# Batch norm between attention layers: turned groups kept in PSUM, statistics on VectorE

**Profiler page.** One profiled execution on the slowest core, in us unless ns is written; L12 is line 12 of the kernel. 1 busy time (PEld: TensorE's weight loads), 2 busy tenths in 40 slices (PEclk: granted clock), 3 DMA queues, 4 the chain that ended last, 5 costly groups with the idle time before them and its releaser, 6 DMA issues.

```text
span 8423.3 us, 124315 instructions
## 1 busy us (share of the span) xinstructions
PE 5549.1 (66%) x35700; PEld 4942.3 (59%) x35700; DVE 3931.2 (47%) x13695; ACT 3368.8 (40%) x12586; POOL 4633.3 (55%) x4868
## 2 busy tenths in 40 slices
PE   7445555577777667777746766765666675767676
PEld 5333333566667566677646666664666664666665
DVE  4222222366666566665644444452444443444445
ACT  2222221366666456666623333332333332333333
POOL 2555554366666356666426666626666653666562
PEclk9999999899998888888868888887888886888887
DMA  2110010344444234444313333323333332333332
GB/s 56 22 25 24 23 24 19 100 106 103 106 104 106 65 104 121 124 120 118 94 52 108 107 108 109 108 79 93 108 107 108 107 106 67 109 107 107 106 108 64
DMA packets 489685, 743.91 MB, mean 88 GB/s; under 512 B 219285, under 2 KB 351865, under 8 KB 487973
## 3 DMA queue, kind: packets, MB, share of 16 engines
q1 hardware_dynamic: 307764, 423.98, 16.2%
q0 software_dynamic: 180928, 305.59, 15.1%
q10 hardware_dynamic: 320, 6.40, 0.3%
HBM read 636.97 MB, written 97.83 MB: 87 GB/s over the span
## 4 chain that ended last, share of the span: by engine, by line
PE 18%; issue 13%; another core or an unknown queue 13%; DVE 12%; ACT 5%; DVEq 3%; POOL 0%; ACTq 0%; DMA 0%
DVE AR L1956 5%; PE PS L1368 4%; PE PS L1382 3%; PE PS L1259 2%; PE PS L1283 2%; PE PS L1280 2%; PE PS L1380 2%; DVEq L505 1%; ACT AR L1040 1%; DVE AR L1877 1%; PE PS L1393 1%; DVEq L1956 1%; ACT AR L936 1%; ACT AR L1029 1%
## 5 line engine op out<-in xcount | busy, mean ns | idle before, releaser
L577 POOL DMA_INDIRECT AR<-gtab_d,AR x2436 | 2308.9, 948 | 1523.0 <-issue 625.1
L569 POOL DMA_INDIRECT AR<-ptab_d,AR x1624 | 1545.9, 952 | 1006.0 <-issue 397.3
L1040 ACT ACTIVATE AR<-PS,AR 128x512 f32<-128x512 f32 x609 | 418.5, 687 | 2511.7 <-PE PS L1382 1218.6
L1368 PE MATMUL PS<-AR 128*112 128x132 f32 x4872 | 927.9, 331 | 688.9 <-DVE AR L1956 665.3
L1956 DVE TENSOR_TENSOR AR<-AR,PS 112x132 f32 x2436 | 696.0, 286 | 1191.8 <-issue 448.9
L1368 PEld LDWEIGHTS PS<-AR 128*112 128x112 f32 x4872 | 727.5, 209 | 827.0 <-DVE AR L1956 420.4
L551 POOL DMA_INDIRECT rec_d<-AR x782 | 753.0, 963 | 654.8 <-DVE AR L1563 431.0
L1382 PE MATMUL PS<-AR 128*128 128x128 f32 x4872 | 1024.7, 312 | 27.3 <-issue 27.1
L2033 DVE SCALAR_TENSOR_TENSOR AR<-PS,AR 128x512 f32<-128x512 f32 x609 | 455.2, 747 | 998.3 <-issue 567.8
L1382 PEld LDWEIGHTS PS<-AR 128*128 128x128 f32 x4872 | 898.7, 230 | 29.1 <-issue 28.7
L1259 PE MATMUL PS<-AR 128*112 128x161 f32 x3248 | 673.4, 335 | 340.5 <-DVE AR L1877 175.9
(11 more groups left out here) (345 smaller groups left out, 8872.9 us busy)
## 6 DMA issues: line engine op xcount, KB each, us to landing
AR<-ste_d SPq DMA_DIRECT2D x404, 512.0 KB
AR<-nbb_d SPq DMA_DIRECT2D x303, 224.0 KB
ste_d<-AR SPq DMA_DIRECT2D x101, 512.0 KB
AR<-gtab_d,AR POOLq DMA_INDIRECT x2436
AR<-ptab_d,AR POOLq DMA_INDIRECT x1624
nbb_d<-AR SPq DMA_DIRECT2D x101, 224.0 KB
AR<-key_d SPq DMA_DIRECT2D x94, 224.0 KB
AR<-rec_d SPq DMA_DIRECT2D x812, 8.0 KB
```

Source lines behind the costliest of these rows:

```text
L569: e.indirect_dma_start(out=XJ1[:, t % 32, :], out_offset=None, in_=tabs_d[0][:, :], in_offset=off).then_inc(done_, 16)
L577: e.indirect_dma_start(out=xj2(t)[:, t % 4, :], out_offset=None, in_=tabs_d[1][:, :], in_offset=off).then_inc(done_, 16)
L1368: x = e.matmul(PS[6 + v_ % 2][0:B, (t % 2) * 132:(t % 2 + 1) * 132], SQ4[:, i % 4, t % 4, :], PX[:, i % 5, t % 4, :, :].rearrange("p c h - ...
```

**Old kernel.**

- median of 3 runs: 8513.38 us (8485.4 to 8525.23)
- profiled execution, its own time: 8425.69 us
- its span: 8423.3 us
- TensorE busy: 5549.1 us, 66%
- VectorE busy: 3931.2 us, 47%
- ScalarE busy: 3368.8 us, 40%
- GpSimd busy: 4633.3 us, 55%
- mean granted TensorE clock: 0.882

**Task.**

```python
for i in range(N_LAYERS):                       # 3 layers
    edge_e = (edge_attr @ We[i]).reshape(-1, HEADS, CH)
    h = _gatv2_layer(h, src, dst, edge_e, Wl[i], bl[i], Wr[i], br[i], att_w[i], bias[i])
    h = _batch_norm(h, gamma[i], beta[i])       # mean and variance over the 3125 nodes
    h = jax.nn.leaky_relu(h, negative_slope=0.02)
return h @ Wf + bf

def _batch_norm(x, gamma, beta):
    mu = jnp.mean(x, axis=0)
    var = jnp.var(x, axis=0)
    return (x - mu) * jax.lax.rsqrt(var + BN_EPS) * gamma + beta
```

**Patch.** The seven turned groups go to seven PSUM banks and are not evicted. VectorE runs `bn_stats` on each bank and `bn_aggr` over the seven results, which gives mean and variance; the bias is added to the mean alone, and the shift is formed from it as before. ScalarE takes a root of a constant ahead of the wait, and its scaling pass reads the PSUM banks and writes XT. The next layer's products use banks 4 to 7, so TensorE waits for the scaling of the groups that lie there. The first layer's input (`gat0`) is turned and evicted as before.

```diff
-        JT = LE[:, 0, 0:TG]
+        BST, MV, ROOT = RL[:, 1, 20:62], RL[:, 1, 62:64], RL[:, 1, 64:65]
+TURNED = (4, 5, 6, 7, 0, 1, 2)
 # scalar_program
-                p = ("gat1", "gat2", "fin")[l]
-                w.wait_ge(s_w[7 + 2 * l], 48)
-                for g in range(7):
-                    n = TG if g < 6 else 3 * B + LASTB
-                    w.wait_ge(s_tp, tp_at(p, g))
-                    x = e.activation(XT[:, g * TG:g * TG + n], PS[g % 4][:, 0:n], ACT.Identity, bias=GBC[:, 2:3], accum_out=ST[:, g:g + 1])
-                    if n < TG:
-                        x = e.activation(XT[:, g * TG + n:(g + 1) * TG], PS[g % 4][:, n:TG], ACT.Identity, bias=GBC[:, 2:3])
-                    done(x, s_ts)
-                w.wait_ge(s_dve, DV[f"nm{l}"])
-                for g in range(7):
-                    n = TG if g < 6 else 3 * B + LASTB
-                    if g > 0:
-                        w.wait_own()
-                    x = e.activation(JT[:, 0:n], XT[:, g * TG:g * TG + n], ACT.Square, bias=ST[:, 16:17], accum_out=ST[:, 8 + g:9 + g])
-                    if g < 6:
-                        done(x)
-                done(x, s_act)
+                e.activation(ROOT, eps[:, :], ACT.Sqrt)
                 w.wait_ge(s_dve, DV[f"vr{l}"])
-                done(e.activation(ST[:, 17:18], ST[:, 17:18], ACT.Sqrt, bias=eps[:, :], scale=1.0 / N), s_act)
+                done(e.activation(ST[:, 17:18], MV[:, 1:2], ACT.Sqrt, bias=eps[:, :]), s_act)
                 w.wait_ge(s_dve, DV[f"ab{l}"])
-                for g in range(9):
+                for g in range(10):
                     if g < 7:
-                        done(e.activation(XT[:, g * TG:(g + 1) * TG], XT[:, g * TG:(g + 1) * TG], ACT.Identity,
+                        done(e.activation(XT[:, g * TG:(g + 1) * TG], PS[TURNED[g]][:, 0:TG], ACT.Identity,
                                           scale=ST[:, 18:19], bias=ST[:, 19:20]), s_aff)
-                    if l < 2 and g >= 2:
-                        for b in range(4 * g - 8, 4 * g - 4):
+                    if l < 2 and g >= 3:
+                        for b in range(4 * g - 12, 4 * g - 8):
                             gat_out(l + 1, b)
 # tensor_program
-            def turn_groups(p, src, ready):
+            def turn_groups(p, src, ready, banks):
                 for g in range(7):
                     w.wait_ge(s_dve, ready(g))
-                    w.wait_ge(s_ts, tp_at(p, g - 4))
+                    if p == "gat0":
+                        w.wait_ge(s_ts, tp_at(p, g - 4))
                     for k in range(4):
-                        x = e.transpose(PS[g % 4][:, k * B:(k + 1) * B], src[:, 4 * g + k, 0:128], ident[0:B, 0:B])
+                        x = e.transpose(PS[banks[g]][:, k * B:(k + 1) * B], src[:, 4 * g + k, 0:128], ident[0:B, 0:B])
                         w.wait_ge(s_dve, DV[f"hc{l - 1}_{b // 4}"])
+                        w.wait_ge(s_aff, 7 * (l - 1) + min(b + 3, 4))
 # vector_program
-                w.wait_ge(s_ts, tp_at(("gat1", "gat2", "fin")[l], 6))
-                v(e.tensor_reduce(ST[:, 15:16], ST[:, 0:7], AX.X, ALU.add))
-                w.wait_own()
-                mile(e.tensor_scalar(ST[:, 16:17], ST[:, 15:16], -1.0 / N, None, ALU.mult), f"nm{l}")
+                for g in range(7):
+                    n = TG if g < 6 else 3 * B + LASTB
+                    w.wait_ge(s_tp, tp_at(("gat1", "gat2", "fin")[l], g))
+                    v(e.bn_stats(BST[:, 6 * g:6 * g + 6], PS[TURNED[g]][:, 0:n]))
+                w.wait_own()
+                mile(e.bn_aggr(MV, BST), f"vr{l}")
+                w.wait_ge(s_w[7 + 2 * l], 48)
+                w.wait_ge(s_dve, DV[f"vr{l}"])
+                v(e.tensor_tensor(ST[:, 15:16], MV[:, 0:1], GBC[:, 2:3], ALU.add))
+                w.wait_own()
+                v(e.tensor_tensor(ST[:, 16:17], GBC[:, 2:3], ST[:, 15:16], ALU.subtract))
                 if l < 2:
                     gat_weights(l + 1)
                     gat_init(l + 1)
-                w.wait_ge(s_act, AC[f"sq{l}"])
-                mile(e.tensor_reduce(ST[:, 17:18], ST[:, 8:15], AX.X, ALU.add), f"vr{l}")
                 w.wait_ge(s_act, AC[f"sd{l}"])
```

More of the change, by code:

```diff
@@ L388, in gnn_program @@
                     "wf1 wu1 us1_0 h1_0 us1_1 h1_1 on0 x0_0 x0_1 us1_2 h1_2 on1 x1_0 x1_1 us1_3 h1_3 on2 x2_0 x2_1 on3 x3_0 x3_1 "
[3 rows of a table removed]
[3 rows of a table added]
                     "hc2_4 y2_0 y1_1 hc2_5 y3_0 y2_1 hc2_6 y4_0 y3_1 y5_0 y4_1 y6_0 y5_1 y6_1")
         AC = places("rec1 rec0 rms0 rms1 us0_0 tw0_0 us0_1 tw0_1 us0_2 tw0_2 us0_3 tw0_3 us1_0 tw1_0 us1_1 tw1_1 "
-                    "on0 x0 us1_2 tw1_2 on1 x1 us1_3 tw1_3 on2 x2 on3 x3 sq0 sd0 sq1 sd1 sq2 sd2 z0 z1 y0 z2 y1 z3 y2 z4 y3 z5 y4 z6 y5 y6")
+                    "on0 x0 us1_2 tw1_2 on1 x1 us1_3 tw1_3 on2 x2 on3 x3 sd0 sd1 sd2 z0 z1 y0 z2 y1 z3 y2 z4 y3 z5 y4 z6 y5 y6")
         PM = places("tot cinit blk be0 exp be1")
@@ L1350, in tensor_program @@
                     w.wait_ge(s_aev, aev_at("out", NB - 1))
-                    turn_groups(p, X, lambda g: DV[f"x{(4 * g + 3) // CH}_1"])
+                    turn_groups(p, X, lambda g: DV[f"x{(4 * g + 3) // CH}_1"], (0, 1, 2, 3, 0, 1, 2))
                 for b in range(NB):
@@ L1434, in tensor_program @@
                         scores(j - 1)
-                turn_groups(("gat1", "gat2", "fin")[l], H2, lambda g: DV[f"ov{l}_{g}"])
+                turn_groups(("gat1", "gat2", "fin")[l], H2, lambda g: DV[f"ov{l}_{g}"], TURNED)
             for g in range(7):
```

**Outcome.** Run time stayed within half a per cent, down by 0.22%.

The changed kernel takes 8491.96 us (median of 14 runs, 8461.84 to 8512.89) against 8512.31 us of the kernel before (14 runs beside them, 8479.29 to 8529.81). The ratio is 0.9978, with a 95% interval of 0.9968 to 0.9987: faster by 19 us, or 11 to 27 us. That is inside the 0.5% band that the prediction gave the most chance, on its faster side.

A forecast was written before the change was run, and what follows sets the result against it. It took a chain of dependent operations on three engines, three times per run, as the limit. About 4 us in each of two layers and 5 us in the last sum to 13 us, 0.15%: 8500 us, range 8465 to 8527.

The forecast's parts named there:

- the 0.5% band: Whole kernel: time within 0.5% of the kernel before, chance 0.82; faster by over 0.5% 0.14, slower 0.04.
- a chain that sets the end: End of each attention layer: dependent operations on three engines are the limit; time taken off shortens the run almost one for one.
- the pitch of the statistics: Behind VectorE's divisions: seven statistics operations at about 0.62 us give 4.3 us, aggregation 0.3; scaling starts about 4.6 us earlier.
- what is given back: Start of next layer's products: TensorE waits for three scalings, four before its second block, losing 0.6 to 0.8 us.
- the last gap: After the last layer: neither the next layer's setup nor TensorE's wait, so about 5 us saved, against about 4 elsewhere.
- the next layer's setup on VectorE: Between division and scaling, layers with a next one: the setup, 0.94 us, now runs while the root is taken.

**Why the prediction was right, and where a step of it was off.**

**The main cause.** The kernel became faster (ratio 0.9978, interval 0.9968 to 0.9987, about 19 us of 8512 us) because between attention layers the variance now comes from seven statistics operations and one aggregation on VectorE, directly behind its divisions, where it had needed two passes of ScalarE one after the other and a table load. The rows after the last layer, first of the kernel before (divisions, first and last row of the eviction pass, first and last of the square pass, root), then of the changed kernel (divisions, statistics, aggregation, root, scaling):

```profile
8381.97 4.30 DVE L2086 TENSOR_TENSOR AR<-AR 112x512 f32<-112x512 f32 x7
...
8383.82 0.64 ACT L1053 ACTIVATE AR<-PS,AR 128x448 f32<-128x448 f32 x1 [14.44 <-PE PS L1179]
...
8388.63 0.27 ACT L1055 ACTIVATE AR<-PS,AR 128x11 f32<-128x11 f32 x1
...
8389.32 0.67 ACT L1062 ACTIVATE AR<-AR 128x448 f32<-128x448 f32 x1 [0.42 <-DVE AR L2091]
...
8394.64 0.19 ACT L1062 ACTIVATION_READ_ACCUMULATOR AR<-AR 128x1 f32 x1
...
8396.14 0.29 ACT L1067 ACTIVATE AR<-AR,eps 128x1 f32<-128x1 f32 x1
```

```profile
8449.87 4.30 DVE L2073 TENSOR_TENSOR AR<-AR 112x512 f32<-112x512 f32 x7
...
8454.09 3.80 DVE L2078 BATCH_NORM_STATS2 AR<-PS 128x6 f32<-128x448 f32 x7
8457.92 0.35 DVE L2080 BATCH_NORM_AGGREGATE AR<-AR 128x2 f32<-128x42 f32 x1
8458.31 0.29 ACT L1052 ACTIVATE AR<-AR,eps 128x1 f32<-128x1 f32 x1 [19.51 <-DVE AR L2080]
...
8459.29 4.42 ACT L1056 ACTIVATE AR<-PS,AR 128x448 f32<-128x448 f32 x7 [0.69 <-DVE AR L2094]
```

The root starts 8.44 us after the first division; it was 14.17 us. That is 5.73 us less, of which 1.09 us are the load (measured by taking the load alone off the chain of the kernel before) and 4.6 us the passes with their sums. Of the two passes it is the second that went: the statistics end 8.02 us after the first division, later than the eviction pass had ended (6.93 us), but nothing of the length of the square pass (5.51 us) follows them. The three gaps, each from the first division of a layer to the first gather of the next one or to the end, became 4.68, 4.87 and 5.80 us shorter, 15.35 us in all. The shortening reaches the end: with each statistics operation run five times the gaps grew by 46.1 us, and the kernel took 1.0035 times the time of before where 1.0036 follows from the gaps.

**That the change acts on a chain that sets the end, one for one.** Right, as that run shows. The prediction's sum was 13 us; the gaps measure 15.35 us. The forecast range, 8465 to 8527 us, holds the median of the kernel before too, so that the time fell into it says little of the mechanism; the gaps do. The sum is 2 us short because three of its terms were off in the same direction: the pitch of the statistics, what is given back, and the last gap.

**The price of a statistics operation on PSUM, 0.62 us, taken from a 112x512 operation of 0.69 us.** As the length of one row it was right, 0.617 us in the median. As the pitch it was too high: back to back they start 0.53 us apart, and seven take 3.81 us, where the sum had 4.3 us. With the aggregation (0.34 us, estimated at 0.3) the first scaling came 10.35 us after the first division, against the 10.7 us that the prediction's times amount to: 5.0 us earlier than before instead of 4.6.

The page VectorE: DVE Perf Modes of the Trainium skill (The TRN2 errata) counts a PSUM source at 120 cycles plus one per element; for 448 elements at 0.96 GHz that is 0.59 us, an estimate from its figures. The measured row of 0.617 us is near it, the pitch of 0.53 us is under it.

**That the next layer's setup on VectorE now stands in the chain.** Right: after the first two layers the first scaling follows the start of the root by 1.91 us, and by 0.98 us after the last, where there is no setup. So 0.93 us of the gain is not had in two gaps of three. The prediction gave the last gap about 5 us for lack of that setup and of the wait below; its own terms, 4.6 us and the 0.94 us of the setup, make 5.5 us, and it measured 5.80 us.

**That TensorE's wait for three scalings, and four before its second block, gives back 0.6 to 0.8 us.** This step is off. TensorE does start later, as forecast, 2.10 us after the first scaling instead of 1.47. What is not so is that the whole of it is lost at the end of the stage, that is, of the next layer's products between the first scaling and ScalarE's last eviction of them. That last eviction behind the first attention layer, in the kernel before and in the changed one:

```profile
5687.85 0.28 ACT L1009 ACTIVATE AR<-PS 112x128 f32<-112x128 f32 x1 [0.16 <-PE PS L1361]
```

```profile
5759.60 0.28 ACT L1011 ACTIVATE AR<-PS 112x128 f32<-112x128 f32 x1 [0.16 <-PE PS L1348]
```

It starts 19.07 us after the first scaling before and 19.43 us in the changed kernel: 0.36 us later, not 0.6 to 0.8. Both stages had 14 of their 112 matmuls at the lower clock level (0.50) before the clock rose to the higher (1.00), so this compares like with like. A second pair at like clock, with 17 such matmuls each, agrees: 19.24 us behind the first layer with the groups also copied to XT, where the wait is gone, and 19.62 us behind the second layer in the changed kernel without the early root. Between the first and the last of these matmuls TensorE was idle for 0.78 us before and 0.54 us in the changed kernel, so 0.24 us of the late start went into idle time that had been there already. Behind the second layer the two kernels themselves, 19.70 us before and 19.61 us changed, do not show the cost, as 25 and 18 matmuls ran there at the lower level.

**What was not needed.** The change is described by two more things than the statistics. Keeping the groups in PSUM brings nothing, and it is what TensorE's wait comes from: with a copy to XT beside the statistics the three gaps add up to 103.19 us instead of 103.28 us, and the kernel takes 0.9982 times the time of before (0.9967 to 0.9997), the same within the intervals. Loading the root's table ahead by a line of its own brings nothing either: without that line the gaps to the first scaling stay at 10.34, 10.35 and 9.41 us, because the load then runs by itself in ScalarE's idle time.

**What stays open.** The middle of the timed interval is 4 us above the sum of the gaps; runs of one kernel differ by 50 us, so this isn't resolved, and nothing in the traces asks for a further cause. No run took the square pass away and left the rest, or took one-pass statistics on ScalarE, so the runs do not tell whether it matters that VectorE takes them; the 4.6 us of the passes are what remains when the load is taken off.

**What to carry to other kernels.**

Where a stage ends in a reduction that every engine waits for, count the dependent passes between the last producer and the first consumer, and let the statistics be taken in one pass directly behind the producer: here that cut 15 us to 10 us per layer, while moving the data less often changed nothing. When the gain is a fifth of a per cent and runs differ by 0.6%, measure the gaps in the traces, and repeat an operation of the gap a few times to see that its length really goes into the total. In these runs ScalarE's table load left the chain as soon as the engine was idle before it; an explicit early load was worth its line (1.09 us) only where that engine was busy right up to the wait.

**What the runs showed of the hardware.**

- A table load of ScalarE is not held by the semaphore wait of the activation that it serves: in the run without the early root it ended at 8451.03, and its activation waited until 8470.75. It took 1.28 us, and the activation could start 0.01 us behind it (8396.14 after a load from 8394.85).
- Statistics operations on 128x448 from PSUM have rows of 0.617 us but start 0.53 us apart when nothing stands between them, 35 in a row as well as seven.
- The scaling from PSUM takes ScalarE 0.723 us in the median, that from SBUF 0.751 us.
- From the first scaling to the last eviction of the stage the time goes with TensorE's granted clock: 19.43 us at 0.86 in the changed kernel, but 20.23 us at 0.80 in the run without the early root, with the same instructions in the stretch. In the first the clock was at its lower level (0.50, 0.42 us per matmul) for 14 matmuls and then at its higher (1.00, 0.27 us), in the second for 27. A comparison of such stretches between runs should be made at like clock.
